# Moving half of the v projections and taps, the second filter rotation and the cosine products in a Hyena and mixture-of-experts block

### What does this kernel compute?

```python
res = u @ w_in.T + b_in                        # 4 x 512 x 384
res = _depthwise_conv3(res.transpose(0, 2, 1), conv_w, conv_b)
res = res.reshape(B, ORDER + 1, D, L)
x, v = res[:, :-1], res[:, -1]                 # two gates, and v
h = _hyena_filter(L, D, w1, b1, w2, b2, filt_bias, filt_decay)
for n in range(ORDER):
    v_fft = jnp.fft.rfft(v, n=2 * L, axis=-1)
    h_fft = jnp.fft.rfft(h[n], n=2 * L, axis=-1)
    y = jnp.fft.irfft(v_fft * h_fft, n=2 * L, axis=-1)[..., :L]
    v = y * x[:, n]
return v.transpose(0, 2, 1) @ w_out.T + b_out
...
x = x + ga * attention(h)                      # then the experts on the second norm
```

### Which lines change?

The projections and taps of `v` for batches 2 and 3 leave the start: TensorE projects them between the two frequency tiles of step 0, ScalarE takes them after the second pair of cosine products, and VectorE does their taps after the first `add_products`. The fold of step 0, tile 0, moves ahead of the second rotation. The eight cosine products of `rotate` go from VectorE to ScalarE (`by_cosine`). `ga` and `ga_sign` get memory of their own, and VectorE's wait for `ga_done` goes. ScalarE's first two weight splits move behind the late projections, and its split of the second pair of batches behind the copy of the odd part. Two short hunks are left out: the new name of the tuple of tiles, and the semaphore `cos_done`.

```diff
@@ -141,6 +141,8 @@
         w_in_t = sb("w_in_t", [P, GROUPS * D])
         w_out_t = sb("w_out_t", [P, D])
         w_out_g = sb("w_out_g", [P, B, D])
+        ga = sb("ga", [P, B, D])
+        ga_sign = sb("ga_sign", [P, B, D])
         gate_w_t = sb("gate_w_t", [P, E])
         cols = sb("cols", [P, 15])
         tap_bias = sb("tap_bias", [P, 3, GROUPS])
@@ -176,8 +178,7 @@
         gates, xhat, comb_t = (mid[k] for k in ("gates", "xhat", "comb_t"))
         small = overlay(
             "region_products",
-            [("silu_rep", [P, B, P], F32), ("ga", [P, B, D], F32),
-             ("ga_sign", [P, B, D], F32), ("turns", [HID, L], F32), ("angle", [HID, L], F32)],
+            [("silu_rep", [P, B, P], F32), ("turns", [HID, L], F32), ("angle", [HID, L], F32)],
             [("y", [P, NK, 2, 2 * HW], F32), ("even_odd", [P, 2, 2 * HW], F32)],
         )
         filt = overlay(
...
@@ -277,7 +278,7 @@
             return v[:, m] if m < B else gates[:, (m - B) // B, m % B]
 
         def conv_bank(m):
-            return bank[2 + m if m < B else m % 2 if m in step_projections(1) else 6 + m % 2]
+            return bank[2 + m if m < HB else m % 2 if m in step_projections(1) else 6 + m % 2]
 
         def step_projections(s):
 
@@ -286,6 +287,11 @@
         def step_batches(s):
 
             return range(HB * (s % 2), HB * (s % 2) + HB)
+
+        def filter_parts(folded, side):
+
+            return [folded[:, side, i * HW:(i + 1) * HW].rearrange("p (n d) -> p n d", n=ORDER)
+                    for i in ((0, 1), (1, 0))[side]]
 
         def slot(s, kt):
 
@@ -508,7 +514,7 @@
                                          bias=conv_bias[:, i, g:g + 1], scale=cols[:, 6 + g:7 + g])
                 last.then_inc(mid_done, 1)
 
-            for m in range(B):
+            for m in range(HB):
                 project(m)
 
             def split_weights(q):
@@ -530,12 +536,22 @@
                 sc.activation(tok_hi[:, :, b], bank[b % 2][:].rearrange("p (j d) -> p j d", j=NJ),
                               ACT.Copy).then_inc(tok_hi_done, 1)
 
+            def by_cosine(kt):
+
+                act_e.wait_ge(folded_done, 2 * kt + 2)
+                folded = banks[:, FILTER_EVEN[kt]:FILTER_EVEN[kt] + 2]
+                for side in range(2):
+                    hc, hs = filter_parts(folded, side)
+                    i = 2 * kt + side
+                    cos = consts[:, 4 + i:5 + i]
+                    sc.activation(filt_c[:, :, i], hc, ACT.Copy, scale=cos).then_inc(cos_done, 1)
+                    sc.activation(filt_s[:, :, i], hs, ACT.Copy, scale=cos).then_inc(cos_done, 1)
+
             copy_odd(0, bank[FILTER_ODD[0]])
             for b in range(HB):
                 split_tokens(0, b)
+            by_cosine(0)
             copy_odd(1, bank[FILTER_ODD[1]])
-            for q in range(EARLY_CHUNKS):
-                split_weights(q)
 
             def split_spectra(q):
 
@@ -565,13 +581,21 @@
                 if s != 1:
                     copy_odd(NK + NK * s, bank[STEP_ODD[0]])
                 if s == 0:
+                    by_cosine(1)
+                    for m in range(HB, B):
+                        project(m)
+                    for c in range(EARLY_CHUNKS):
+                        split_weights(c)
+                copy_odd(NK + NK * s + 1, bank[STEP_ODD[1]])
+                if s == 0:
                     for b in step_batches(1):
                         split_tokens(1, b)
-                copy_odd(NK + NK * s + 1, bank[STEP_ODD[1]])
+                    spectra_and_weights(s, 0)
                 if s < 2:
                     for m in step_projections(s):
                         project(m)
-                spectra_and_weights(s, 0)
+                if s:
+                    spectra_and_weights(s, 0)
 
             def normalise(b, tiles=range(NJ)):
 
@@ -786,13 +810,11 @@
             def rotate(kt):
 
                 folded = banks[:, FILTER_EVEN[kt]:FILTER_EVEN[kt] + 2]
-                two = lambda a: a.rearrange("p (n d) -> p n d", n=ORDER)
                 for side in range(2):
-                    hc, hs = (two(folded[:, side, i * HW:(i + 1) * HW]) for i in ((0, 1), (1, 0))[side])
+                    hc, hs = filter_parts(folded, side)
                     i = 2 * kt + side
-                    cos, sin, neg = (consts[:, 4 * a + i:4 * a + i + 1] for a in (1, 2, 3))
-                    ve.tensor_scalar(filt_c[:, :, i], hc, cos, None, ALU.mult)
-                    link(ve.tensor_scalar(filt_s[:, :, i], hs, cos, None, ALU.mult))
+                    sin, neg = (consts[:, 4 * a + i:4 * a + i + 1] for a in (2, 3))
+                    dve.wait_ge(cos_done, 2 * i + 2)
                     ve.scalar_tensor_tensor(filt_c[:, :, i], hs, sin, filt_c[:, :, i], ALU.mult, ALU.add)
                     ve.scalar_tensor_tensor(filt_s[:, :, i], hc, neg, filt_s[:, :, i], ALU.mult,
                                             ALU.add).then_inc(filt_done, 1)
@@ -884,36 +906,43 @@
                                         weight_sum[:, at].unsqueeze(2).to_broadcast([P, NJ, E]), ALU.mult,
                                         ALU.mult).then_inc(comb_done, 1)
 
-            for m in range(B):
-                outer_taps(m)
-            for b in range(HB):
-                split_tokens(0, b)
-            for kt in range(NK):
-                if kt:
-                    dve.wait_ge(filt_done, 2 * kt)
-                fold(kt, FILTER_EVEN[kt])
-                rotate(kt)
-            dve.wait_ge(filt_done, 2 * NK)
-            dve.wait_ge(ga_done, B)
             def fold_step(s, kt):
 
                 if NK * s + kt:
                     dve.wait_ge(y_done, NK * s + kt)
                 fold(NK + NK * s + kt, STEP_EVEN[kt])
 
+            for m in range(HB):
+                outer_taps(m)
+            fold(0, FILTER_EVEN[0])
+            for b in range(HB):
+                split_tokens(0, b)
+            rotate(0)
+            fold(1, FILTER_EVEN[1])
+            fold_step(0, 0)
+            rotate(1)
+            dve.wait_ge(filt_done, 2 * NK)
+
             LAST = STEPS - 1
             for s in range(LAST):
                 for kt in range(NK):
-                    fold_step(s, kt)
+                    if s + kt:
+                        fold_step(s, kt)
+                    if (s, kt) == (0, NK - 1):
+                        for b in step_batches(1):
+                            split_tokens(1, b)
 
                     if s and kt == NK - 1:
                         for b in step_batches(s - 1):
                             gate(s - 1, b)
                     multiply_spectra(s, kt)
-                    if s + kt == 0 or (1 <= s and kt == NK - 1):
+                    if 1 <= s and kt == NK - 1:
                         for b in step_batches(s + 1):
                             split_tokens(s + 1, b)
                     add_products(s, kt)
+                    if s + kt == 0:
+                        for m in range(HB, B):
+                            outer_taps(m)
                     if (s, kt) in ((0, 1), (1, 0)):
                         for m in step_projections(s):
                             outer_taps(m)
@@ -1037,7 +1066,7 @@
                 g, b = conv_place(m)
                 if m < B:
                     pe.wait_ge(h_t_done, b + 1)
-                elif m == B:
+                if m == HB:
                     pe.wait_ge(filt_done, 2)
                 te.matmul(conv_bank(m)[:], w_in_t[:, g * D:(g + 1) * D], h_t[:, b], start=True,
                           stop=True).then_inc(proj_mm, 1)
@@ -1054,9 +1083,8 @@
 
             for b in range(B):
                 turn_norm(b, 0)
-                if b:
+                if 1 <= b <= HB:
                     project(b - 1)
-            project(B - 1)
             pe.wait_ge(h_lo_done, 1)
             pe.wait_ge(dft_in, 32)
 
@@ -1078,17 +1106,15 @@
                                             v[:, b, 2 * P * jj + par:2 * P * (jj + 1):2], ident[:])
                     last.then_inc(v_t, 1)
 
-            def step_forward(s):
+            def step_forward(s, kts=range(NK)):
 
                 b = step_batches(s)[0]
                 pe.wait_ge(tok_lo_done, HB * (s + 1))
-                for kt in range(NK):
+                for kt in kts:
                     if s:
                         pe.wait_ge(y_done, NK * (s - 1) + kt + 1)
                     elif kt:
                         pe.wait_ge(filt_done, 2 * NK)
-                    else:
-                        pe.wait_ge(v_done, B)
                     forward(bank[STEP_EVEN[kt]], bank[STEP_ODD[kt]], kt, lambda t: (tok_hi[:, t, b:b + HB], tok_lo[:, t, b:b + HB]))
 
             def back(s, b):
@@ -1144,7 +1170,10 @@
             filter_forward(0)
             to_tokens(0)
             filter_forward(1)
-            step_forward(0)
+            step_forward(0, (0,))
+            for m in range(HB, B):
+                project(m)
+            step_forward(0, (1,))
             to_tokens(1)
```

(4 more changed lines are left out.)

### What did one profiled run look like?

One profiled execution on the slowest core, in us unless ns is written; L12 is line 12 of the kernel. 1 busy time (PEld: TensorE's weight loads), 2 busy tenths in 40 slices (PEclk: granted clock), 3 DMA queues, 4 the chain that ended last, 5 costly groups with the idle time before them and its releaser, 6 DMA issues.

```text
span 305.1 us, 4344 instructions
## 1 busy us (share of the span) xinstructions
PE 251.4 (82%) x1258; PEld 203.7 (67%) x1258; DVE 227.8 (75%) x538; ACT 146.1 (48%) x264; POOL 167.3 (55%) x136
## 2 busy tenths in 40 slices
PE   2778929697888919655999599989899999999993
PEld 0644928485886918655887378767588888888871
DVE  1897995999799799668555966999956667567660
ACT  1436531664526316304977255353555555555550
POOL 0300994688666856101985356454566566565662
PEclk9999975999999978895999979999999999999999
DMA  6793003001210100053332125257239543237601
GB/s 172 236 422 125 2 0 103 0 3 52 54 54 0 54 0 0 8 124 77 115 103 86 62 74 135 75 131 131 77 99 157 154 138 127 93 128 141 141 6 34
DMA packets 17993, 28.16 MB, mean 92 GB/s; under 512 B 3155, under 2 KB 7828, under 8 KB 17462
## 3 DMA queue, kind: packets, MB, share of 16 engines
q1 hardware_dynamic: 17398, 23.73, 29.2%
q0 software_dynamic: 576, 4.19, 3.6%
HBM read 26.61 MB, written 1.31 MB: 91 GB/s over the span
## 4 chain that ended last, share of the span: by engine, by line
DVE 29%; POOL 27%; issue 20%; PE 16%; ACT 3%; DMA 1%; POOLq 1%; SPq 0%; DVEq 0%; ACTq 0%
POOL act_lo L461 21%; PE bank L992 4%; PE bank L993 3%; PE bank L994 3%; DVE y L815 3%; DVE bank L816 3%; DVE stats L684 2%; PE bank L1033 2%; DVE y L824 2%; POOL x L406 2%; DVE bank L783 1%; DMA pos_t<-in_pos_t 1%; DVE v L830 1%; DVE y L823 1%; DVE tok_lo L803 1%
## 5 line engine op out<-in xcount | busy, mean ns | idle before, releaser
L461 POOL TENSOR_TENSOR act_lo<-act,act_hi 128x512 fp32r<-128x512 f32 x68 | 87.8, 1294 | 81.4 <-ACT act_hi L626 81.1
L961 DVE TENSOR_TENSOR act<-bank,pair_weights 128x512 f32<-128x512 f32 x64 | 44.2, 690 | 34.5 <-PE bank L994 30.2
L992 PE MATMUL bank<-tok_hi,w_lo 128*128 128x512 f32 (+1 forms) x136 | 56.4, 414 | 2.0 <-DVE act L965 1.4
L993 PE MATMUL bank<-tok_lo,w_hi 128*128 128x512 f32 (+1 forms) x136 | 54.5, 401 | 0.0
L637 ACT ACTIVATE bank<-bank 128x512 f32<-128x512 f32 x64 | 37.1, 581 | 36.4 <-PE bank L994 36.2
L994 PE MATMUL bank<-tok_hi,w_hi 128*128 128x512 f32 (+1 forms) x136 | 54.4, 400 | 0.0
L626 ACT ACTIVATE act_hi<-act 128x512 fp32r<-128x512 f32 x68 | 42.4, 623 | 22.6 <-DVE act L965 22.1
L965 DVE TENSOR_TENSOR act<-bank,act 128x512 f32<-128x512 f32 x64 | 44.3, 692 | 7.0 <-ACT bank L637 2.9
L992 PEld LDWEIGHTS bank<-tok_hi,w_lo 128*128 128x128 f32 x136 | 26.1, 192 | 9.2 <-DVE act L965 3.1
L994 PEld LDWEIGHTS bank<-tok_hi,w_hi 128*128 128x128 f32 x136 | 26.1, 192 | 6.3
L992 PE MATMUL bank<-act_hi,w_lo 128*128 128x512 f32 x68 | 27.9, 410 | 2.8 <-POOL act_lo L461 2.8
(11 more groups left out here) (151 smaller groups left out, 526.4 us busy)
## 6 DMA issues: line engine op xcount, KB each, us to landing
pair_weights<-comb_rows SPq DMA_DIRECT2D x128, 128.0 KB, 3.0
w_stage<-in_w_experts SPq DMA_DIRECT2D x8, 384.0 KB, 3.2
x<-in_x SPq DMA_DIRECT2D x4, 256.0 KB, 5.9
fwd_hi<-in_fwd_hi POOLq DMA_DIRECT2D x1, 1024.0 KB, 5.3
fwd_lo<-in_fwd_lo POOLq DMA_DIRECT2D x1, 1024.0 KB, 7.0
inv_hi<-in_inv_hi POOLq DMA_DIRECT2D x1, 1024.0 KB, 9.8
inv_lo<-in_inv_lo POOLq DMA_DIRECT2D x1, 1024.0 KB, 12.2
out<-x SPq DMA_DIRECT2D x4, 256.0 KB, 2.4
```

What stands on the lines that cost most here:

```text
L461: gp.tensor_tensor(act_lo[:, half_slot(u)], act[:, u % USLOTS], act_hi[:, half_slot(u)].bitcast(F32), ALU.subtract).then_inc(act_lo_done, 1)
L961: ve.tensor_tensor(act[:, u % USLOTS], bank[UP_BANKS[u % USLOTS]][:], pair_weights[:, u % WSLOTS], ALU.mult).then_inc(gated_done, 1)
L992: te.matmul(dst, sl, mh, start=start, stop=False)
L993: te.matmul(dst, sh, ml, start=False, stop=False)
```

### What were the times without the change?

| stretch, us from the start | PE busy | DVE busy | ACT busy | POOL busy | granted PE clock |
|---|---|---|---|---|---|
| 30 to 46 | 9.80 | 15.62 | 7.22 | 15.43 | 0.88 |
| 46 to 54 | 7.64 | 4.70 | 1.36 | 3.15 | 0.60 |
| 54 to 63 | 6.01 | 8.83 | 4.89 | 7.03 | 1.00 |
| 63 to 82 | 15.95 | 18.32 | 11.17 | 14.88 | 1.00 |
| 82 to 130 | 35.97 | 40.44 | 18.67 | 29.46 | 0.90 |
| 130 to 305 | 157.47 | 119.50 | 90.62 | 94.20 | 0.97 |

### What was expected?

It took VectorE to set the pace where the change acts: 3.2 us of cosines plus 3.2 us of filled gap less 0.7 us of hops gave 5.7 us off, hence 299.3 us, range 297.8 to 302.3 us.

### What happened to the run time?

Change in run time: -1.1%.

The kernel after takes 302.01 us in the median (four runs, 300.48 to 304.49) against 305.56 us for the kernel before on the same chip (four runs, 304.46 to 307.07). The ratio is 0.9892, with a 95% interval of 0.9845 to 0.9938, so it is faster by about 3.5 us. The profiled execution took 303.16 us, of which 301.4 us are the span.

The account below looks back on a forecast made before the run.

Parts of the forecast that it names:

- VectorE sets the pace: From the norm's end to the parity sum at 78.75 us, VectorE is busy almost without a break, except one 3.23 us gap.
- The cosines are worth 3.2 us: In the rotations, eight cosine products starting about 0.4 us apart leave VectorE for ScalarE, worth 3.2 us.
- The gap is filled, and TensorE's second half of step 0 runs at full clock: Before the second token split, moved taps and early fold fill nearly all 3.2 us; TensorE's product expected at full clock.
- the 4 us forecast: TensorE's second half of step 0 starts some 4 us sooner, after a much shorter idle time.
- New waits cost 0.7 us: New hops to ScalarE, for the cosines and the second pair's tokens, cost 0.7 us together.
- The strongest way to the other side: Cosines at 0.6 us each on VectorE's path (+1.5), gap only moves, half-clocked first half (+2.3): 308.8 us; slower by over 1%: 0.05.
- GpSimd's work on `ga` would hold the first products: Ending about 45.5 us, level with the rotation, `ga` work would hold the first products; its own memory removes that wait.
- The shift reaches the end: What follows the chain depends only on its data, so the 5.7 us shift should reach the end.

Follow-up runs that it names:

- two variants with the same start: Kernel after with the cosine products back on VectorE: ratio 0.9953; kernel after with VectorE's wait for `ga_done` put back: one run, 302.81 us.
- the five edited kernels: After plus two spare matmuls 0.9844; after, cosines on VectorE 0.9953; before, cosines on ScalarE 1.0003; after, `ga` wait kept 302.81 us; before plus six spare matmuls 0.9958.

### Why the kernel became faster, and by less than forecast

The forecast was 299.3 us, with a range of 297.8 to 302.3: 5.7 us off the 304.99 us known then. The measured 302.01 us lie near the slow end of that range.

**The main cause.** The change shortens VectorE's list between the low half of the filter and the first fold of step 1 from 35.08 to 31.08 us, and those 4.0 us are still there after the first routing of tokens to experts (123.1 us instead of 127.1). VectorE does 3.8 us less work there (31.85 to 28.04 us busy), the eight cosine products with the waits between them. Its old gap of 3.23 us before the second split of tokens is gone, but 3.04 us of new gaps took its place. Alone, the cosines on ScalarE in the old order (with `ga` in its own memory) gave 2.11 us of that stretch, and the new order with the cosines on VectorE 2.29 us, the latter in an execution in which the filter's first product kept the full clock. Together, with that clock kept up by two spare matmuls, whose results nobody reads, they gave 5.42 us. The measured time fell by 3.55 us, from 305.56 to 302.01 us.

**VectorE sets the pace: right.** In all eight traces it is idle for at most 4.9 of the 30 to 35 us of this stretch, and its busy time depends on nothing but the place of the cosines.

**The cosines are worth 3.2 us: a little low.** They were worth 3.8 us, because the starts 0.4 us apart leave out the waits that tied them to the products behind them: from the second cosine of a pair to the next product it was 0.50 us (38.38 to 38.88), four times. ScalarE's are 0.36 us apart, and VectorE does not wait for them in the new order; in the old order it waited 0.98 and 0.97 us.

**The gap is filled, and TensorE's second half of step 0 runs at full clock: right.** It started 2.15 us sooner (44.21 us instead of 46.36), not the 4 us forecast, but that product ran at a granted clock of 1.00 after 1.52 us of idle time, where it had run at half after 6.46 us. That the old gap hung on it was right too: six spare matmuls in the kernel before brought the product to full clock and the gap from 3.23 to 0.59 us.

**New waits cost 0.7 us: the term that was wrong.** I had put only hops to ScalarE there, for the cosines and the second pair's tokens, and those cost VectorE nothing. The new waits are 1.60 and 1.44 us, and both are for TensorE. The 1.44 us are the row of products on TensorE, which the early fold of step 0 now runs into; they stay with the clock at full (1.31 us). The 1.60 us are for the greater part the clock: the two `v` projections that left the start had kept TensorE busy up to 1.08 us ahead of the filter's first product. Without them it idled 3.31 us, the granted clock fell to half at 31.0 us, and the product ended at 34.20 us where it had ended at 32.73. Two spare matmuls in their place brought the clock back, the gap to 0.28 us and the stretch down by 1.42 us. I had priced the clock only where the change helps it, and, as a way to the other side, in the first half of step 0, which kept it. With the measured terms the sum is 3.8 + 3.2 - 3.0 = 4.0 us in place of 3.2 + 3.2 - 0.7 = 5.7 us. That 302.01 us fell into the range owes something to luck: the cosines, put 0.6 us too low, made up for part of waits put 2.3 us too low.

The Trainium skill, "TensorE: Matmul & The Clock Gate", Part 1, says that TensorE's clock falls to half after idle time and that the number of matmuls that one kernel runs at the lower clock differs from run to run. On the first the traces agree: in both profiles of the kernel after the clock fell to 0.50 at the filter's first product, after 3.31 and 3.18 us of idle time. On the second they show less: the eight runs of the kernel after have mean granted clocks of 0.948 to 0.954, but no kernel was profiled at both clocks at this product; the two executions that kept 1.00 there without the projections, after 3.07 us, are of two variants with the same start.

**The strongest way to the other side, 308.8 us, did not come.** It had ScalarE's products wholly on VectorE's path (eight at 0.6 us less the 3.2 us saved are +1.6 us, where I wrote +1.5), the gap only moved, and a first half of step 0 at half clock. In the trace ScalarE's products hold VectorE nowhere, and the first half ran at 1.00. The gap did in part move: 3.04 us of waits stand where 3.23 stood.

**GpSimd's work on `ga` would hold the first products: right.** With that wait put back they stood 3.04 us for GpSimd. The own memory for `ga` is thus a condition of the gain, worth 2.99 us of the stretch where the filter's product has the full clock, and 1.57 us beside the kernel after as profiled.

**The shift reaches the end: mostly.** From the first fold of step 1 to the transposes after the first routing all eight traces take 63.4 to 63.8 us, so no part of the shift is lost there; in the kernel after 0.3 us were lost behind it (178.3 us to the end, against 178.0). That is not safe in general, as this last part took between 176.5 and 179.8 us. With the cosines alone on ScalarE the stretch was 2.11 us shorter and the time the same (ratio 1.0003, 0.9958 to 1.0047); in its trace the same 19 matmuls from the next routing product on ran at a granted clock of 0.53, against 0.92 before, and took 2.1 us longer. Three of its ten executions, with a higher mean clock (0.943 against 0.929), took 302.41 to 303.17 us, near 0.993 of the kernel before.

What stays open is how often the filter's product falls to half clock in the kernel after. Its eight times run from 299.46 to 304.49 us; both profiles show the fall, and they are from the upper half of those times (303.16 and 302.4 us). Both profiles also ran the products right behind the first routing's transposes at 0.52 and 0.56, which took 1.5 us longer than in the traces of the five edited kernels, where they ran at 1.00. The four times of the kernel with the spare matmuls lie between 299.67 and 300.78 us. That the lower times of the kernel after are those without a fall at the filter's product is argued, not shown; the later fall could make them too.

### What carries over to other kernels?

When work is moved away, look at what TensorE did there just before its next long product: here two projections that looked like mere delay had kept it busy, both profiles without them show the clock falling, and that gave back 1.4 us of a gain of 5.4. Where whole times scatter, compare the time between two events that the change cannot reorder, and follow the shift from mark to mark: here it arrived whole at the first routing in every trace, and only behind it did the executions part. On the engine that sets the pace, count busy time and gaps apart, and go through the new order for every producer it asks sooner than before, not only for the engine that receives the moved work. Removing work from that engine paid more where something else stood ready in the waits that opened: the same cosines gave 2.1 us in the old order and 3.1 us in the new one.

### What did the runs show of the hardware that was not expected?

Idle times of TensorE that differ by 0.11 to 0.24 us were followed by different clocks: 3.07 us by 1.00, 3.18 and 3.31 us by 0.50, with the same instructions up to there. The length of the idle time just ahead of a product was not all that counted: ahead of the transposes after the first routing it was 2.33 us in three traces, and the 3 us that follow ran at 0.52 to 0.56. And the clock far behind a shift of 2 us was another: with the cosines alone on ScalarE 19 matmuls 80 us after the stretch ran at 0.53 where the kernel before ran them at 0.92, and in seven of ten executions the 2.1 us won early were gone by the end.
